# Window attention on 32x32 tiles of TensorE, without query transfers, with tokens in patch order

**Trace summary.** How to read it: one execution, slowest core, us unless ns; L and a number is a source line. 1 busy time by engine, 2 the same in 40 slices (tenths; PEclk the granted TensorE clock), 3 DMA queues, 4 the chain that set the end, 5 groups by cost and what they waited for, 6 DMA issues and landing times.

```text
span 744.6 us, 30030 instructions
## 1 busy us (share of the span) xinstructions
PE 576.6 (77%) x10894; PEld 434.5 (58%) x10894; DVE 657.9 (88%) x1843; ACT 541.9 (73%) x1200; POOL 558.5 (75%) x778
## 2 busy tenths in 40 slices
PE   2367576577676557755699999999999999999995
PEld 0256465466565556644366666666666666666664
DVE  4379799799999879984799999999999999999994
ACT  2378799789998664440488878887888788877884
POOL 7476678678776336663488888888888888888887
PEclk9987667766767655555799999999999999999998
DMA  7513312511111400000000000000000000000000
GB/s 176 100 13 57 57 12 22 88 9 12 11 10 16 130 2 0 0 1 1 1 9 11 9 14 7 7 7 14 7 7 7 10 11 7 7 7 14 9 9 13
DMA packets 93483, 16.87 MB, mean 23 GB/s; under 512 B 91961, under 2 KB 91962, under 8 KB 92730
## 3 DMA queue, kind: packets, MB, share of 16 engines
q1 hardware_dynamic: 93434, 16.21, 12.7%
HBM read 10.58 MB, written 3.21 MB: 19 GB/s over the span
## 4 chain that ended last, share of the span: by engine, by line
DVE 28%; issue 20%; POOL 19%; PE 11%; ACT 8%; SPq 8%; DMA 4%; POOLq 1%; DVEq 1%; ACTq 0%
SPq L229 7%; POOL yc L518 7%; DVE hl L896 6%; POOL acc L524 6%; DVE ln_n L327 5%; DMA spread_buf<-q_s 4%; ACT hh L653 3%; DVE spread_buf L710 2%; DVE smax L303 2%; ACT ye L661 2%; POOL pt_l L479 2%; DVE px L749 2%; DVE h L768 1%; ACT xa L642 1%; PE ps L940 1%
## 5 line engine op out<-in xcount | busy, mean ns | idle before, releaser
L896 DVE SCALAR_TENSOR_TENSOR hl<-ps,hh 128x512 f16<-128x512 f32 (+1 forms) x400 | 259.5, 669 | 6.1 <-ACT hh L653 2.7
L653 ACT ACTIVATE hh<-ps 128x512 f16<-128x512 f32 (+1 forms) x400 | 233.0, 587 | 37.6 <-PE ps L1082 37.1
L1097 PE MATMUL ps<-f_h,hh 128*128 128x64 f16 x1600 | 181.9, 193 | 17.7 <-DVE hl L896 17.7
L1097 PEld LDWEIGHTS ps<-f_h,hh 128*128 128x128 f16 x1600 | 147.4, 98 | 75.6 <-DVE hl L896 38.2
L1099 PE MATMUL ps<-f_h,hl 128*128 128x64 f16 x1600 | 182.0, 193 | 0.0
L1098 PE MATMUL ps<-f_l,hh 128*128 128x64 f16 x1600 | 182.0, 193 | 0.0
L1098 PEld LDWEIGHTS ps<-f_l,hh 128*128 128x128 f16 x1600 | 143.9, 98 | 19.8
L518 POOL TENSOR_TENSOR yc<-ye,comb 128x256 f32<-128x256 f32 (+1 forms) x200 | 130.1, 651 | 29.1 <-ACT ye L661 11.3
L1081 PE MATMUL ps<-xa,w_h 128*128 128x512 f16 (+1 forms) x400 | 151.2, 378 | 0.0
L1082 PE MATMUL ps<-xb,w_l 128*128 128x512 f16 (+1 forms) x400 | 150.6, 377 | 0.0
L1099 PEld LDWEIGHTS ps<-f_h,hl 128*128 128x128 f16 x1600 | 144.2, 98 | 0.0
(11 more groups left out here) (149 smaller groups left out, 1569.1 us busy)
## 6 DMA issues: line engine op xcount, KB each, us to landing
img<-in_x SPq DMA_DIRECT2D x8, 784.0 KB, 8.8
out_dram<-acc SPq DMA_DIRECT2D x24, 128.0 KB, 2.0
spread_buf<-q_s SPq DMA_DIRECT2D x168, 14.0 KB, 2.2
img<-in_f SPq DMA_DIRECT2D x1, 1024.0 KB, 5.4
img<-in_f SPq DMA_DIRECT2D x1, 512.0 KB, 6.7
img<-in_fb SPq DMA_DIRECT2D x1, 512.0 KB, 8.4
img<-in_x SPq DMA_DIRECT2D x2, 252.0 KB, 3.9
late_consts<-in_late SPq DMA_DIRECT2D x1, 356.0 KB
```

What stands on the lines that cost most here:

```text
L653: nc.scalar.activation(hh[e % 2][:, m, 0:n], z_src(e, m, n), ACT.Relu).then_inc(S["h_hi"], 1)
L896: nc.vector.scalar_tensor_tensor(hl[e % 2][:, m, 0:n], z_src(e, m, n), 0.0, hh[e % 2][:, m, 0:n], ALU.max, ALU.subtract).then_inc(S["h_lo" ...
L1097: nc.tensor.matmul(dst, hi, f2_h[:, f * NM + m, :], start=False, stop=False, skip_group_check=True)
```

**Starting point.**

- time, median of 3 runs: 745.57 us (744.74 to 745.72)
- the profiled execution: 746.47 us, span 744.6 us
- granted TensorE clock, mean: 0.843
- busy, share of the span: TensorE 77%, VectorE 88%, ScalarE 73%, GpSimd 75%
- instructions: 30030, of them TensorE 10894 matmuls and as many weight loads

**Computes.**

```python
qkv = (xt @ w1.T + b1).reshape(b, ht, wd, c, 3)
qkv = jnp.roll(qkv, (-2, -2), axis=(1, 2))         # shifted windows
...                                                # to (b, heads, 14, 14, 16 tokens, 8)
wei = einsum('bhijpe,bhijqe->bhijpq', Q, K) / scale + pos_emb[rel] + masks
out = einsum('bhijpq,bhijqe->bhijpe', softmax(wei), V)
h = out @ w2.T + b2                                # (4, 3136, 64)
h = concatenate([cls_tok, h], axis=1)
h = h + linear_attention(layernorm(h))
h = h + experts(layernorm(h))
```

**Modification.**

- Scores, V and the products with V run as 32-row or 32-column matmuls at a tile position. A step's 56 + 28 + 56 small matmuls become 224 + 112 + 224. V is computed straight from the tokens, without xrep, into one of two PSUM banks.
- qx holds two heads to 32 rows; it is written by two ScalarE copies on all 128 partitions. The query transfers are gone.
- The low keys go from GpSimd to VectorE, straight from PSUM; ScalarE no longer makes a float32 copy of the keys.
- The host hands x over rolled and in patch order; tokens are loaded for two steps at a time into a ring of two places. The expert weights have a staging buffer of their own.
- The stage lists of all engines are ordered anew, and the attention loops are unrolled. The rows of w2 are doubled to take a high and a low row for each output channel of attention.

```diff
-    for h in range(SENT):
-        eng.dma_start(qx[g % 2][rows, :, h, :], q_s[rows, :].rearrange("p (w q) -> p w q", q=WIN))
...
 def take_tokens(g, u):
-    for ip in range(2):
-        nc.gpsimd.tensor_copy(dst(0, ip), rows(0, ip)).then_inc(S["xs_ready"], 1)
-    for ip in range(2):
-        nc.gpsimd.tensor_tensor(dst(C, ip), rows(C, ip), dst(C, ip), ALU.subtract).then_inc(S["xs_lo"], 1)
+    src = xf[:, g // 2 % RING, g % 2 * AT:(g % 2 + 1) * AT]
+    nc.gpsimd.tensor_copy(xs[u][:, :], src).then_inc(S["xs_hi"], 1)
+    nc.gpsimd.tensor_tensor(xs[u][C:P, :], src[C:P, :], xs[u][C:P, :], ALU.subtract).then_inc(S["xs_lo"], 1)
-    attn_steps([(low_part, 5), (normalise, 4), (shift, 3), (k_low, 2), (take_tokens, 0)], None)
+    attn_steps([(low_part, 5), (normalise, 4), (shift, 3), (take_tokens, 0)], None)
...
 def k_high(g, u):
-    nc.scalar.activation(k_h[:, :], ps_k, ACT.Identity, bias=bias_k[:, :])
-    nc.scalar.activation(k_f[u % 2], ps_k, ACT.Identity, bias=bias_k[:, :]).then_inc(S["k_hi"], 1)
+    nc.scalar.activation(k_h[:, :], ps_k, ACT.Identity, bias=bias_k[:, :]).then_inc(S["k_hi"], 1)
 def spread(g, u):
-    rows = slice(SENT * QROWS, P)
-    for j in range(2):
-        ins = nc.scalar.activation(qx[u % 2][rows, :, SENT + j, :], q3, ACT.Copy, scale=pair_m[rows, j:j + 1])
+    for a in range(2):
+        ins = nc.scalar.activation(qx[u % 2][:, :, a, :], q3, ACT.Copy, scale=pair_m[:, a:a + 1])
 def v_high(g, u):
-    for hp in range(4):
-        nc.scalar.activation(v_diag(u % 2, hp, 0), v_src(hp), ACT.Copy).then_inc(S["v_hi"], 1)
+    nc.scalar.activation(v_diag(u % 2, 0), v_src(u % 2), ACT.Copy).then_inc(S["v_hi"], 1)
-    attn_steps([(q_high, 2), (k_high, 2), (p_high, 5), (pair_high, 5), (v_high, 5), (spread, 2), (o_high, 6), (exp, 3)], act.Fori)
+    attn_steps([(q_high, 2), (p_high, 5), (pair_high(0), 5), (k_high, 2), (spread, 2), (v_high, 5), (pair_high(1), 5),
+                (o_high, 6), (exp, 3)], None)
...
-def replicate(g, u):
-    nc.vector.tensor_copy(xrep[:, :, :, :], ...)
 def v_low(g, u):
-    for hp in range(4):
-        ins = nc.vector.tensor_tensor(v_diag(u % 2, hp, 1), v_src(hp), v_diag(u % 2, hp, 0), ALU.subtract)
+    nc.vector.tensor_tensor(v_diag(u % 2, 1), v_src(u % 2), v_diag(u % 2, 0), ALU.subtract).then_inc(S["v_lo"], 1)
+def k_low(g, u):
+    nc.vector.scalar_tensor_tensor(k_l[:, :], ps_k, bias_k[:, :], k_h[:, :], ALU.add, ALU.subtract).then_inc(S["k_lo"], 1)
-    attn_steps([(q_low, 2), (sums, 4), (reciprocals, 4), (replicate, 4), (scores, 3), (maxima, 3), (pair_low, 5),
-                (turn, 4), (v_low, 5), (o_low, 6)], dve.Fori)
+    attn_steps([(sums, 4), (q_low, 2), (reciprocals, 4), (scores, 3), (maxima, 3), (k_low, 2), (o_low, 7), (v_low, 5),
+                (turn, 4), (pair_low, 5)], None)
...
 def v(g, u):
     for n in range(NP):
-        toks = xrep[:, n, :, :].rearrange("p a b -> p (a b)")
-        nc.tensor.matmul(ps_v[:, n * C:n * C + C], toks, wv_h, start=True, stop=False)
-        ins = nc.tensor.matmul(ps_v[:, n * C:n * C + C], toks, wv_l, start=False, stop=True)
+        toks = xs[u][:, n * 2 * WIN:(n + 1) * 2 * WIN]
+        for wv in (wv_h, wv_l):
+            heads = wv.rearrange("p (a h e) -> p a h e", a=2, h=NH // 2)
+            for hp in range(NH // 2):
+                ins = nc.tensor.matmul(ps_v[u % 2][32 * hp:32 * hp + 32, n * 2 * HE:(n + 1) * 2 * HE], toks,
+                                       heads[:, :, hp, :], start=wv is wv_h, stop=wv is wv_l, tile_position=(0, 32 * hp))
 def s(g, u):
     for w in range(NW):
-        q = qx[u % 2][:, w, :, :].rearrange("p h q -> p (h q)")
-        nc.tensor.matmul(ps_s[u % 2][:, cols], q, k_h[:, cols], start=True, stop=False)
-        ins = nc.tensor.matmul(ps_s[u % 2][:, cols], q, k_l[:, cols], start=False, stop=True)
+        for k in (k_h, k_l):
+            for i in range(NH // 2):
+                rows = slice(32 * i, 32 * i + 32)
+                q = qx[u % 2][rows, w, :, :].rearrange("p a q -> p (a q)")
+                ins = nc.tensor.matmul(ps_s[u % 2][rows, cols], q, k[rows, cols], start=k is k_h, stop=k is k_l,
+                                       tile_position=(32 * i, 32 * i))
 def av(g, u):
     for n in range(NP):
-        for a in range(2):
-            for part in range(2):
-                ins = nc.tensor.matmul(dst, vx[u % 2][:, n, a, :], px[u % 2][:, part, n, a, :, :]..., start=k == 0, stop=k == 3)
+        for k in range(4):
+            a, part = k // 2, k % 2
+            for hp in range(NH // 2):
+                rows = slice(32 * hp, 32 * hp + 32)
+                ins = nc.tensor.matmul(ps_o[u % 2][rows, n * 2 * WIN:(n + 1) * 2 * WIN], vx[u % 2][rows, n, a, :],
+                                       probs, start=k == 0, stop=k == 3, tile_position=(32 * hp, 32 * hp))
-    attn_steps([(qk, 2), (s, 3), (v, 5), (av, 6)], pe.Fori)
+    attn_steps([(qk, 2), (s, 3), (av, 6), (v, 4)], None)
```

More of the change, by code:

```diff
@@ L38 @@
 MASKED = -1e30
-IMG_SLOT = (HT + 3) * WD
+RING = 2
 TINY = float(np.finfo(np.float32).tiny)
@@ L79, in swin_linattn_moe @@
         one_rows = sb("one_rows", [P, P], F16)
-        img = sb("img", [P, 2, IMG_SLOT])
-        strip = sb("strip", [P, HT, 2])
+        stage = sb("stage", [P, HT * WD + E * HID + E * C])
+        xf = sb("xf", [P, RING, 2 * AT])
         xs = [sb(f"xs{i}", [P, AT], F16) for i in range(4)]
-        xrep = sb("xrep", [P, NP, 4, 2 * WIN], F16)
         k_h, k_l = sb("k_h", [P, AT], F16), sb("k_l", [P, AT], F16)
@@ L87, in swin_linattn_moe @@
         spread_buf = sb("spread_buf", [P, 4, NW * P], F16)
-        qx = [spread_buf[:, i, :].rearrange("p (w h q) -> p w h q", h=NH, q=WIN) for i in range(2)]
+        HW = NW * 2 * WIN
+        qx = [spread_buf[:, i, 0:HW].rearrange("p (w a q) -> p w a q", a=2, q=WIN) for i in range(2)]
         sc = [sb(f"sc{i}", [P, AT]) for i in range(2)]
@@ L93, in swin_linattn_moe @@
         px = [sb(f"px{i}", [P, 2, NP, 2, 2, WIN], F16) for i in range(2)]
+        vx = [spread_buf[:, 2 + i, 0:HW].rearrange("p (n a c) -> p n a c", a=2, c=4 * HE) for i in range(2)]
         def px_part(u, part, w):
@@ L101, in by_window @@
             return buf[:, :].rearrange("p (n q) -> p n q", q=WIN)
-        vx = [spread_buf[:, 2 + i, :].rearrange("p (n a c) -> p n a c", a=2, c=P) for i in range(2)]
         o_h = sb("o_h", [P, B * TOK], F16)
@@ L137, in swin_linattn_moe @@
         hl = [sb(f"hl{i}", [P, NM, T], F16) for i in range(2)]
-        k_f = [t[:, :, :].rearrange("p a b -> p (a b)").bitcast(F32)[:, 0:AT] for t in hh]
         ye = [sb(f"ye{i}", [P, NT, C]) for i in range(2)]
@@ L141, in swin_linattn_moe @@
         acc = [sb(f"acc{i}", [P, NT, C]) for i in range(2)]
-        flat = img[:, :, :].rearrange("p a b -> p (a b)")
+        flat = stage[:, :]
         FB1 = HT * WD
@@ L152, in bank @@
             return ps[:, 512 * i:512 * (i + n)]
-        ps_q, ps_k, ps_v = bank(0)[:, 0:AT], bank(1)[:, 0:AT], bank(2, 2)
+        ps_q, ps_k, ps_v = bank(0)[:, 0:AT], bank(1)[:, 0:AT], [bank(2), bank(3)]
         ps_s = [bank(4)[:, 0:AT], bank(5)[:, 0:AT]]
@@ L172, in y_src, with v_src, v_diag @@
             return ps_ye[e % 2][0:w, 0:nt * C].rearrange("p (t c) -> p t c", c=C)
[L174 to L182, removed]
+        def v_src(u):
+            return ps_v[u][:, 0:NP * 2 * HE].rearrange("p (n a e) -> p n a e", a=2, e=HE)
+        def v_diag(u, lo):
+            base = vx[u]
+            return bass.AP(base.tensor, base.offset + lo * HE, [list(base.ap[0]), [8 * HE, NP], [6 * HE, 2], [1, HE]])
         def o_src(u, ip):
@@ L189, in o_dst @@
             return buf[:, bass.ds(g * AT + ip * AT // 2, AT // 2)].rearrange("p (a j b) -> p j a b", a=WS, b=WS)
-        names = ("consts tables late zeroed img_top img0 img1 strip w_hi split xs_ready xs_lo xrep_ready k_hi k_lo q_hi q_lo qx_placed qx_act "
+        names = ("consts tables late zeroed x0 x1 w_hi split xs_hi xs_lo k_hi k_lo q_hi q_lo qx_ready "
                  "qk_done v_done s_done o_done v_hi v_lo sc_ready max_ready shift_ready exp_ready sum_ready rec_ready "
@@ L202, in swin_linattn_moe, with load_tokens, tokens_in @@
         block = ctx.enter_context(nc.Block())
[L204 to L208, removed]
-            for half in range(2):
[L211 to L226, removed]
-            for h in range(SENT):
-                rows = slice(h * QROWS, (h + 1) * QROWS)
-                eng.dma_start(qx[g % 2][rows, :, h, :], q_s[rows, :].rearrange("p (w q) -> p w q", q=WIN))\
-                    .then_inc(S["qx_placed"], 16)
+        def load_tokens(eng, pair):
+            if pair >= RING:
+                eng.wait_ge(S["xs_lo"], 2 * (pair - RING) + 2)
+            b, at = pair * 2 // ABB, pair * 2 % ABB * AT
+            first = min(2, ABB - pair * 2 % ABB)
+            for half in range(2):
+                dst = xf[C * half:C * half + C, pair % RING, :]
+                eng.dma_start(dst[:, 0:first * AT], x[b, :, at:at + first * AT]).then_inc(S[f"x{pair % RING}"], 16)
```

(139 more changed lines are left out.)

**Predicted.** The prediction took VectorE to bound attention: 1.07 us less work a step, about 30 us over 28 steps, plus some 4 us from filling the pipeline, gave 712 us, range 692 to 790.

**Effect.** The kernel now needs 29.5% more time.

| | before | after |
|---|---|---|
| median | 745.64 us (744.74 to 748.0, 4 runs) | 966.68 us (963.77 to 968.07, 4 runs) |
| profiled span | 744.6 us | 964.8 us |
| end of attention's last subtraction | 264.97 us | 485.22 us |
| one full attention step | 7.86 us | 16.8 us |

The change makes the kernel slower: the ratio after to before is 1.2953 (95% interval 1.2911 to 1.2995), 221.0 us. Attention ends 485.22 − 264.97 = 220.25 us later, so nothing behind it matters here. The step of after is read from the first key projection of each step: from the fifth start, at 40.4 us, to the 28th, at 427.7 us, it is (427.7 − 40.4) / 23 = 16.8 us. The first four steps take some 8 us each, because TensorE does not yet have all its stages in them.

A forecast was written before the change was run, and what follows sets the result against it.

The forecast's parts named there:

- VectorE sets the pace.: In attention: VectorE, busy 76.42 of 80.00 us, bounds each 448-token step, 7.86 us before and 6.75 to 6.85 us after.
- The saving of 1.07 us a step on VectorE: In an attention step: −0.62 copy into xrep, −1.13 V subtractions, +0.68 low keys; about 30 us over 28 steps.
- V's single subtraction: On VectorE in attention: four subtractions of 0.377 us become one on all 128 partitions, about 0.38 us.
- the low keys: On VectorE in attention: an added instruction, sized like the low queries at 0.676 us a step.
- The filling and draining of the pipeline: At the pipeline's filling: ending the DMA queue's alternation of images and queries should save some 4 us.
- If four tiles overlap, four of them cost little more than one before, some 5 us a step, under VectorE's pace.: On TensorE in attention: 560 small matmuls replace 140 a step, taking some 5 us if four tiles overlap.
- the 6.45 us put for VectorE: In an attention step: VectorE's work after the change, some 6.45 us, before adding the idle share.
- The way to the other side: On TensorE: each instruction pays 26 ns; over 15 us a step, kernel about 960 us; with milder forms, a third.
- The chance of a third for slower: For the whole kernel: slower 0.32, against faster 0.63 and same 0.05.

**Why the prediction was wrong.**

The main cause: TensorE ran out of instructions. The change makes 1128 instructions of the 288 that TensorE had for an attention step and unrolls them; they were delivered in blocks of 256, one in about 3.8 us, and TensorE, which executes a block in about 1.2 us, stood still for 263.9 us in 121 gaps of about 2 us. In the trace of the change 97 of the 102 longest stops hold the transfer of one block, and TensorE goes on 1.2 to 1.6 us after its end. VectorE, 96% busy before, fell to 33%. With the same tile matmuls executed out of short loops, which kept the instruction traffic at the 0.51 MB of before instead of 2.31 MB, the kernel took 827.98 us and had no gap over 0.3 us in its tile stages; with half of them written and run twice it took 781.97 us. With one 128x128 matmul in place of each four tiles, steps still unrolled, it took 659.49 us. So of the 307.2 us between that kernel and the change, 185 us at least are shown to be delivery by taking half the written instructions away, and the trace of the change puts 264 us there. The rest, some 43 us, is about what TensorE's own work explains: it was busy for 203.1 us in attention, 7.25 us a step, where VectorE set a pace of 5.60 us with one matmul for four. The Trainium skill ("Runtime: NRT & Kernel Launch", Instruction fetch mechanics) states that instructions come in 16 KiB blocks of 256 while the current one executes, and that crossing a boundary is mostly hidden. The bursts of about 128 pairs agree with the block; the gaps of 2.0 to 3.2 us do not agree with "hidden".

- "VectorE sets the pace." True before (76.42 of 80 us) and with one matmul for four (79.48 of 80 us); false in the changed kernel, where TensorE's gaps carry the chain.
- The saving of 1.07 us a step on VectorE. Its terms were right: V's single subtraction took 0.38 us and the low keys 0.67 us, as sized. The sum was too small. With one matmul for four the step fell from 7.86 to 5.60 us, 2.26 us: the two low-pair instructions fell from 0.92 to 0.58 us each (0.68 us a step), and 0.3 us of idle time went; some 0.2 us is not split further. The low pairs were priced as if their 0.92 us were their own. In the trace of the kernel before, 51 of 56 begin while a GpSimd TENSOR_TENSOR runs and end 0.13 us after it; with one matmul for four 23 of 56 do, and in the changed kernel none. Those that begin with nothing running there take 0.29 to 0.33 us in all three. The filling and draining of the pipeline, put at some 4 us without a row that shows it, gave about 23: the kernel with one matmul for four is 86.7 us faster than before, and 28 x 2.26 = 63.3 us of that are steps.
- "If four tiles overlap, four of them cost little more than one before, some 5 us a step, under VectorE's pace." This is the step that failed. The overlap was there: groups of four tiles started 27 to 36 ns apart where one matmul had taken 26. But the step counted execution alone and left out that 1128 instructions must arrive, which cost 263.9 / 28 = 9.4 us a step of standing still. Its size was off as well, though by less: TensorE's own work was 203.1 / 28 = 7.25 us a step, over the 6.45 us put for VectorE and the 5.60 us measured. So even without the gaps TensorE would have set the pace, at about 966.7 − 263.9 = 703 us by estimate. That this lies near the 712 us predicted would have been luck, with VectorE's saving too small and TensorE's work too short. The page of before listed the queue that carries them, and the diff took TensorE's hardware loop away; neither entered the sum.
- The way to the other side, that each instruction pays a spacing of 26 ns whatever its tile, came to about 960 us, and 966.68 was measured. The agreement is a coincidence. Pairs on four tiles start 7 to 9 ns apart inside a burst, and 594 pairs a step out of short loops took 11.7 us, not 16. The rule cited for it, some 60 cycles for each matmul however short (the Trainium skill, "TensorEngine Tiling (Array Packing)", Instruction Overhead), does not hold for tiles side by side in this trace.
- The chance of a third for slower was fair; the range, which ended at 790 us, left out the very time that the text named.

**What to carry to other kernels.**

Before a change multiplies an engine's instructions, work out what it asks of delivery: instructions a step, over 256, over the step's time; here 4.4 blocks for 7.25 us of work, one in 1.6 us, left TensorE idle, and 2.2 blocks for 9.3 us, one in 4.2 us, did so only once. A loop body of about 1100 instructions was kept while one of 4536 was not. When the page names "issue" as the releaser in mid-stage at even distances, compare the instruction queue's bytes before looking at the work itself. A predicted time that is hit says little about the mechanism until a run separates the two that give it.

**What the runs showed of the hardware.**

- From the start of one block of TensorE's instructions to the start of the next the changed kernel took some 3.5 us: 1.1 us to the transfer, 1.0 us for its 16 KB, 1.4 us to the first weight load.
- VectorE's low pairs (TENSOR_SCALAR, float16 in and out) took 0.29 to 0.33 us alone and 0.82 to 1.03 us when they began inside a GpSimd TENSOR_TENSOR in the kernel before, ending 0.13 us after it.
- Four 32-row tiles overlap (four pairs in about 30 ns); two 64-row tiles did not gain: 112 pairs in 3.0 us, 27 ns a pair, as much as one 128-row matmul each.
- Unrolled steps of 288 instructions were delivered in time at 5.60 us a step: 1.1 blocks in that time left VectorE busy 99%.
- A return in a short hardware loop cost TensorE 0.3 to 0.5 us (at one return groups stood 0.36 and 0.20 us apart, against some 30 ns).
- The clock in the windows of the changed kernel reads 1.00 throughout, while its projections of 448 columns start 0.37 us apart, 448 / 0.37 us = 1.2 GHz, the lower level. In the kernel before, at 153 us, they start 0.19 us apart, 2.4 GHz. Other executions of the same kernel read 0.727 and 0.83 at the same time within 0.4%. Here the spacing of long matmuls told the level, and the printed clock did not.
